# Weighted neighbour sum of a graph network: one-hots laid out column innermost, all made by VectorE, source tiles applied to a pair of node tiles at once

## What was changed

All eight low columns of a batch are made by VectorE; ScalarE's squares and its share of the low one-hots go. In the one-hot buffers the column of the batch becomes the innermost index, both for VectorE's outputs and inputs and for the matmuls, which now read every eighth element. Two constant tables with the column innermost are copied once. A neighbour product multiplies a source tile by the adjacency of both tiles of the pair in one instruction.

```diff
-            def low_hot(b, m, lists, n_c):
-                return tt(hot_low[:, b, 0:n_c * P].rearrange("p (c l) -> p c l", c=n_c),
-                          iota_b[:, :].unsqueeze(1).broadcast_to([P, n_c, P]),
-                          wide(lists[:, 0, bass.ds(m, n_c)], P), ALU.is_equal)
...
+            link(v.tensor_copy(w_iota_low8, wide(iota_b[:, :], CB)), False)
+            link(v.tensor_copy(w_iota_high8, wide(iota_b[:, 0:NT], CB)))
             v.wait_ge(wl_in, 16)
+
+            def listed(k, m, n_k, width):
+                return wlists[:, k:k + n_k, bass.ds(m, CB)].unsqueeze(2).broadcast_to([P, n_k, width, CB])
...
-                        high_hot(b, m, wlists).then_inc(high_ready, 1)
-                        low_hot(b, m, wlists, CB - CA_WEIGHT)
+                        high = hot_high[:, b, 0:1, :].rearrange("p k (j c) -> p k j c", c=CB)
+                        tt(high, w_iota_high8.unsqueeze(1), listed(1, m, 1, NT), ALU.is_equal).then_inc(high_ready, 1)
+                        tt(hot_low[:, b, :].rearrange("p (k l c) -> p k l c", k=1, c=CB), w_iota_low8.unsqueeze(1),
+                           listed(0, m, 1, P), ALU.is_equal)
                         v.wait_ge(high_ready, i * 2 + (b + q * (P // CB) + 1))
-                        tt(hot_high[:, b, 1:4, :].rearrange("p k (c j) -> p k c j", c=CB),
-                           hot_high[:, b, 0:1, :].rearrange("p k (c j) -> p k c j", c=CB).broadcast_to([P, 3, CB, NT]),
-                           wlists[:, 2:5, bass.ds(m, CB)].unsqueeze(3).broadcast_to([P, 3, CB, NT]),
-                           ALU.mult).then_inc(hot_ready, 1)
+                        tt(hot_high[:, b, 1:4, :].rearrange("p k (j c) -> p k j c", c=CB),
+                           high.broadcast_to([P, 3, NT, CB]), listed(2, m, 3, NT), ALU.mult).then_inc(hot_ready, 1)
...
-                    if not (last and g == n_g - 1):
-                        for b in range(2):
-                            m = q * (P // CB) + (2 * g + 2 + b)
-                            low_hots(m, b, m, CA_WEIGHT)
...
-                    pe.wait_ge(low_ready, b0 + b + 1)
...
-                                ins = mm(ps[:, 4 + 2 * g + h, at:at + NT], hot_low[sl, b, c * P:(c + 1) * P],
-                                         hot_high[sl, b, part, c * NT:(c + 1) * NT],
+                                ins = mm(ps[:, 4 + 2 * g + h, at:at + NT],
+                                         hot_low[sl, b, :].rearrange("p (l c) -> p c l", c=CB)[:, c, :],
+                                         hot_high[sl, b, part, :].rearrange("p (j c) -> p c j", c=CB)[:, c, :],
...
-                    for i in range(w):
-                        ins = mm(p_bank(k0 + par)[:, i * P:(i + 1) * P], T[:, j, :], AW[:, 2 * par + i, j, :],
-                                 start=False, stop=False, skip_group_check=True)
+                    ins = mm(p_bank(k0 + par)[:, 0:w * P], T[:, j, :], AW[:, 2 * par:2 * par + w, j, :],
+                             start=False, stop=False, skip_group_check=True)
```

More of the change, by code:

```diff
@@ L43 @@
 CB = 8
-CA_WEIGHT = 2
 CG = 16
@@ L177, in quick_program @@
         t3_rest = T3[:, :, :, :].rearrange("p a b c -> p (a b c)")[:, 5 * COLS:]
-        n_low = CA_WEIGHT * COLS // CB
-        minus_low = t3_rest[:, 0:2 * n_low].bitcast(F32)
-        squares = t3_rest[:, 2 * n_low:2 * n_low + CA_WEIGHT * P]
+        w_iota_low8 = t3_rest[:, 0:CB * P].rearrange("p (l c) -> p l c", c=CB)
+        w_iota_high8 = t3_rest[:, CB * P:CB * (P + NT)].rearrange("p (j c) -> p j c", c=CB)
         lists = big[:, 0:5 * COLS // 2].bitcast(BF16).rearrange("p (k m) -> p k m", k=5)
@@ L236, in quick_program @@
         wl_in = sem("wl_in")
-        lows_ready = sem("lows_ready")
-        squared = sem("squared")
-        low_ready = sem("low_ready")
         high_ready = sem("high_ready")
@@ L1036, in from_group @@
                 ins.then_inc(grp_free, 1)
[L1038 to L1060, removed]
             act.sem_inc(pair_free, 4)
@@ L1104, in pair_out @@
                         sums_out(q - 1, 1 - par, 2)
-                    if not (last and g == n_g - 1):
-                        for b in range(2):
-                            m = q * (P // CB) + (2 * g + 2 + b)
-                            low_hots(m, b, m, CA_WEIGHT)
                     act.wait_ge(hot_used, q * (P // CB) + (2 * g + 2 + 2))
                     from_group(g % 2, AW[:, 2 * par, :, g * CG:(g + 1) * CG], AW[:, 2 * par + 1, :, g * CG:(g + 1) * CG])
-            minus_lows(wlists, CA_WEIGHT)
-            low_hots(0, 0, 0, CA_WEIGHT)
-            low_hots(1, 1, 1, CA_WEIGHT)
             pair_out(0, 0, False)
```

## What the kernel has to compute

```python
def _L1_gnn_ref(feat, edge_src, edge_dst, edge_weight, W_neigh, W_self, b_self):
    msg = feat[edge_src] * edge_weight[:, None]
    neigh_sum = jax.ops.segment_sum(msg, edge_dst, num_segments=n)
    deg = jax.ops.segment_sum(jnp.ones_like(edge_weight), edge_dst, num_segments=n)
    h_neigh = neigh_sum / jnp.maximum(deg, 1.0)[:, None]
    h_neigh = h_neigh @ W_neigh.T
    return feat @ W_self.T + b_self + h_neigh
...
x = _layernorm(x + _L1_gnn_ref(x, src, dst, edge_weight, ...), axis=-1)
```

## Where the time went without the edit

| | |
|---|---|
| Time, median of 3 runs | 3114.74 us (3112.07 to 3126.93) |
| The profiled execution's own time | 3101.47 us |
| Its span | 3099.2 us |
| Busy: TensorE matmul, weight load | 2426.1 us (78%), 1817.0 us (59%) |
| Busy: VectorE, ScalarE, GpSimd | 1375.5 us (44%), 655.2 us (21%), 813.6 us (26%) |
| Granted TensorE clock, whole span | 0.77 of full |
| Granted clock, unweighted adjacency (200 to 423 us) | 0.51 |
| Granted clock, weighted stage (797 to 852, 852 to 1010, 1010 to 1222 us) | 0.64, 0.87, 0.90 |

### Its profile

How to read it: one execution, slowest core, us unless ns; L and a number is a source line. 1 busy time by engine, 2 the same in 40 slices (tenths; PEclk the granted TensorE clock), 3 DMA queues, 4 the chain that set the end, 5 groups by cost and what they waited for, 6 DMA issues and landing times.

```text
span 3099.2 us, 61415 instructions
## 1 busy us (share of the span) xinstructions
PE 2426.1 (78%) x23968; PEld 1817.0 (59%) x23968; DVE 1375.5 (44%) x2735; ACT 655.2 (21%) x1477; POOL 813.6 (26%) x837
## 2 busy tenths in 40 slices
PE   6848889887688887999999999867666676667573
PEld 4636654445577776964554554556555676556563
DVE  8488864685799997950110101222222222222224
ACT  0124447100577775000110101100000000000000
POOL 0300000000000000000000000077777777777773
PEclk8555579997688998999999999855677555776756
DMA  3200000255000000200000000022222222222221
GB/s 89 43 28 0 0 14 1 94 178 87 3 4 4 4 4 7 57 27 1 1 1 1 1 1 1 21 57 58 56 58 58 58 59 56 58 57 59 58 58 44
DMA packets 98831, 113.20 MB, mean 37 GB/s; under 512 B 35812, under 2 KB 70153, under 8 KB 98395
## 3 DMA queue, kind: packets, MB, share of 16 engines
q0 software_dynamic: 27056, 56.28, 7.1%
q1 hardware_dynamic: 71598, 54.25, 6.6%
HBM read 104.84 MB, written 7.27 MB: 36 GB/s over the span
## 4 chain that ended last, share of the span: by engine, by line
PE 45%; POOL 23%; issue 15%; DVE 12%; DMA 2%; DVEq 1%; ACT 1%; POOLq 0%; SPq 0%; ACTq 0%
POOL quick_big L492 23%; PE quick_ps L1257 22%; PE quick_ps L1386 4%; PE quick_ps L1215 3%; PE quick_ps L1306 3%; DVE quick_hot_high L854 3%; PE quick_ps L1295 3%; PE quick_ps L1330 2%; PE quick_ps L1222 2%; DMA quick_big<-quick_low 2%; PE quick_ps L1179 2%; PE quick_ps L1217 1%; DVE quick_hot_high L697 1%; DVE quick_hot_high L681 1%; PE quick_ps L1423 1%
## 5 line engine op out<-in xcount | busy, mean ns | idle before, releaser
L492 POOL DMA_INDIRECT quick_big<-quick_table,quick_idx x808 | 789.7, 977 | 2115.9 <-DVE quick_idx L917 1870.0
L1257 PE MATMUL quick_ps<-quick_A,quick_T 128*128 128x512 fp8e4 (+1 forms) x3675 | 759.5, 365 | 23.2 <-DVE quick_T L726 23.2
L1417 PE MATMUL quick_ps<-quick_big 128*128 128x128 f32 x1616 | 372.9, 403 | 349.5 <-DVE quick_big L929 313.7
L1257 PEld LDWEIGHTS quick_ps<-quick_A,quick_T 128*128 128x128 bf16 x3675 | 332.8, 99 | 388.1 <-issue 54.4
L1417 PEld LDWEIGHTS quick_ps<-quick_big 128*128 128x128 f32 x1616 | 317.7, 293 | 401.4 <-DVE quick_big L929 339.0
L1423 PEld LDWEIGHTS quick_ps<-quick_big 128*128 128x128 f32 x1616 | 328.0, 309 | 0.0
L1423 PE MATMUL quick_ps<-quick_big 128*128 128x76 f32 x1616 | 325.7, 389 | 0.0
L925 DVE COPY quick_idx<-quick_src_e 128x8 int32 (+1 forms) x98 | 16.8, 172 | 589.7 <-DMA quick_big<-quick_table,quick_idx 589.7
L721 DVE TENSOR_TENSOR quick_T<-quick_T 128x768 f32<-128x768 f32 (+3 forms) x42 | 29.7, 711 | 487.0 <-ACT quick_T L1009 486.7
L929 DVE TENSOR_TENSOR quick_big<-quick_big,quick_ps 128x512 f32<-128x512 f32 x202 | 138.8, 687 | 229.4 <-PE quick_ps L1417 210.9
L1132 ACT COPY quick_big<-quick_ps 128x128 f32<-128x128 f32 x101 | 26.9, 266 | 1011.1 <-PE quick_ps L1411 1011.1
(11 more groups left out here) (186 smaller groups left out, 2224.8 us busy)
## 6 DMA issues: line engine op xcount, KB each, us to landing
quick_big<-quick_low SPq DMA_DIRECT2D x101, 256.0 KB, 3.9
quick_big<-quick_table,quick_idx POOLq DMA_INDIRECT x808, 2.5
quick_big<-in_edge_attr_dram SPq DMA_DIRECT2D x200, 64.0 KB, 1.8
quick_wlist<-quick_big SPq DMA_DIRECT2D x1, 2080.0 KB, 6.8
quick_T<-quick_wlist SPq DMA_DIRECT2D x1, 2080.0 KB, 16.3
quick_table<-quick_T SPq DMA_DIRECT2D x6, 256.0 KB, 2.2
out_dram<-quick_X SPq DMA_DIRECT2D x1, 1536.0 KB
quick_big<-in_dst_dram SPq DMA_DIRECT2D x2, 402.5 KB
```

The source lines that it names most:

```text
L492: pool.indirect_dma_start(out=out_of(r, t), out_offset=None, in_=table[:, :], in_offset=bass.IndirectOffsetOnAxis(ap=idx[:, r, t:t + 1], a ...
L1257: ins = mm(p_bank(k)[:, 0:w * P], T3[:, j, part, :], A8[:, j, c * P:(c + w) * P], start=(j == 0 and part == 0), stop=(j == NT - 1 and part ...
L1417: ins = mm(ps[:, 7, t * P:(t + 1) * P], ea_t[:, r, :], EWB[:, 4 * h + t, :], start=True, stop=True)
```

## A guess before measuring

VectorE was taken to bound the weighted stage (417 of 422 us), then TensorE: 332 us plus some 15 for strided reads, about 347 us. That gain near 75 us gave 3038 us, between 2985 and 3090.

## Timing with the edit

New time over old: 1.051, so slower.

The changed kernel takes 3277.8 us (median of 4 runs, 3260.1 to 3290.2) against 3113.4 us: a ratio of 1.051, with a 95% interval of 1.046 to 1.055. It is slower by 164 us. The profiled execution took 3285.2 us, its span is 3283.0 us.

The account below looks back on a forecast made before the run.

Parts of the forecast that it names:

- VectorE bounds the stage: Weighted adjacency and neighbour sum, about 798 to 1222 us: VectorE's 200 batches fill 417 of 422 us.
- the column-innermost layout takes its batch from 2.08 to 1.41 us: VectorE's work per batch in the weighted adjacency and neighbour sum: 252 + 691 + 465 ns, 282 us for 200.
- TensorE becomes the limit: Weighted adjacency and neighbour sum: VectorE falls below TensorE, whose untouched 332 us would take 90 us off.
- The sum without the strided term: TensorE's untouched need in the weighted adjacency and neighbour sum: 155.7 us one-hot plus 176.7 us neighbour products, 332 us.
- The wide neighbour products bring only a few us: Neighbour products as half as many instructions of twice the columns: only a few us gained, as columns set their pace.
- The strided reads cost some 15 us: TensorE's one-hot operands read with a stride of eight elements: some 15 us allowed, part of the 115 ns being clock.
- The strongest way to end slower: One-hot products at 41 ns whatever the clock: 394 us, stage about 570, kernel some 3260; slower at all 0.14.

## Afterwards

### Why the prediction was wrong

The main cause: TensorE now reads its one-hot operands with a stride of eight bf16 elements, and that takes a product from 13.8 to 31.7 ns. With contiguous reads and all else as changed the kernel takes 3030.7 us, 68 below the kernel before; with strided reads as the only difference from the kernel before it takes 3264.6 us in one execution, 167 more than that kernel. (Both combine elements that do not belong together, so they show what a read costs and give no usable result.) The stride costs 219 us of the stage, 353 to 572 us: 166 in the one-hot products, and 71 in the neighbour products behind them, which ran at a lower granted clock; some 20 us less waiting on TensorE offset part of it.

- *VectorE bounds the stage, and the column-innermost layout takes its batch from 2.08 to 1.41 us.* Right: measured 263 + 684 + 464 ns, against 252 + 691 + 465 from the layout's rows in the earlier adjacency stage. The trace also agrees with the Trainium skill, VectorE: DVE Perf Modes, "What auto-detection actually checks", by which 16-bit operands of step 1 run in a faster mode: here 600 elements fell from 774 to 464 ns.
- *TensorE becomes the limit.* Right: VectorE then idles 305 us for the one-hot products, and TensorE is recorded busy for 557 of 573 us. The sum without the strided term, 332 us, still was too small: with contiguous reads the stage took 353 us, in which TensorE was busy for 316 and waited for the rest, 22 us of it for the weighted copies.
- *The wide neighbour products bring only a few us.* Right: alone they gave a ratio of 1.000 (0.998 to 1.002).
- *The strided reads cost some 15 us, since part of the 115 ns of a strided product in the earlier stage is clock.* This is the step that failed. The term measured 157 us of busy time, not 15, and the 62 us by which the neighbour products grew stood in no term. Nor was the clock a reason: a strided product took 31.8 ns on average both in bursts at a granted clock of 0.50 and in bursts at full clock. The trace of the kernel before already held a sign of that: 48 contiguous products took 0.83 us at a granted clock of 0.50 and 0.78 us at 0.99, so for this size the clock could not make the gap between 16 and 115 ns. In the same trace the adjacency stage's products of 50 moving columns, over 128 rows where the one-hot products here have 64, start some 94 ns apart (eight in 0.94 us, the last lasting 0.28):

```profile
299.97 0.94 PE L1306 MATMUL quick_ps<-quick_hot_high,quick_hot_low 128*128 128x50 bf16 x8
```

That is 1.9 ns for each strided moving column; 25 columns at this price are an estimate of 47 ns. It lies above the 31.7 measured, but it would have been a warning.

- *The strongest way to end slower, with a chance of 0.14 for slower at all: 41 ns per product at any clock, the stage about 570 us, the kernel 3260.* The mechanism was the right one: the strided product's pace does not depend on the clock. That the total came so near is in part luck. The 41 ns are not worked out in the sentence, and the stage's 571 us are made up of other terms: 31.7 ns per product, and neighbour products that the clock made dearer. With the stationary operand (the 128 low one-hot columns that TensorE loads for each product) strided by 16 bytes, the granted clock in the stage was 0.69 to 0.70 in three kernels, with it contiguous 0.85 to 0.88 in four; each of the 600 records of wide neighbour products then took 398 ns of busy time (238.9 us) instead of 280 (168.1 us) with contiguous reads. The stage's mean hides where the clock was low: in the changed kernel it was 0.80 over 84 whole strided bursts and 0.59 over 73 stretches of neighbour products between them, and only the neighbour products pay for it, with 469 ns a record at 0.50 against 245 at full clock. What in the strided load lowers the clock stays open. A busy TensorE alone does not: with only the moving operand strided it was recorded busy for 420 of 440 us at a clock of 0.88.

Why the stage lost rather than merely not gained: before the change TensorE had 86 us of idle time to absorb slower products, and its products then asked for 219 us more than before (157 in the one-hot products, 62 in the neighbour products).

### What to carry to other kernels

A layout that makes the producer's inner loop dense can make the consumer's read sparse; price both sides before moving the index, and against the engine that will be the limit afterwards. To judge a strided read from another stage, first look whether the clock moves such a product at all, and then estimate it by its columns. Here, in one execution, a stride of 8 bytes in TensorE's reads, at 17.8 ns a product, left 29 of the 68 us that the rest of the change is worth with contiguous reads, where 16 bytes lost all of it. What VectorE would pay to write a layout with that stride was not measured.

### What the runs showed of the hardware

- Strided reads have a pace of their own, 31.8 ns a product at a granted clock of 0.50 and at full clock. With only the moving operand (25 weighted one-hot columns) strided by 16 bytes a product takes 24.8 ns, 0.99 ns for each column; with only the stationary one (128 low one-hot columns) 31.6 ns, 0.25 ns for each, four times as fast per column. With both strided it is 31.7 ns: the reads overlap. The Trainium skill, TensorE: Matmul & The Clock Gate, "Weight-path perf modes", says that a fast weight load splits the 128 columns into four chunks read side by side, packed or strided; the factor of four agrees with it, and the page gives no price for the strided case.
- The stride of 8 bytes costs 17.8 ns a product and that of 16 bytes 31.7, against 13.8 contiguous. The Trainium skill, SBUF — State Buffer, in its note on cachelines under "Door 1: The DMA port swizzle", gives SBUF lines of 16 bytes and full bandwidth from two hits per line. The trace agrees that a new line for every element is dear, but two per line were not quite free here; and the page's eight bf16 elements as a stride that costs nothing did not hold.
- The granted clock was 0.70 in the stage with the stationary load strided by 16 bytes, while TensorE was recorded busy for 557 of 573 us; with the stride of 8 bytes it was 0.87, at 357 of 383 us busy, and with only the moving operand strided by 16 bytes 0.88, at 420 of 440. In the changed kernel it was lowest in the neighbour products: it was 1.00 through the strided burst from 845.60 us, 0.53 in the neighbour products behind it (848.64 to 852.16 us) and 0.98 in the strided burst after them.
